# Two interleaved streams in a selective scan, skip terms stored in column order, and a reordered start of a neighbourhood attention

**Profile.** One profiled execution on the slowest core, in us unless ns is written; L12 is line 12 of the kernel. 1 busy time (PEld: TensorE's weight loads), 2 busy tenths in 40 slices (PEclk: granted clock), 3 DMA queues, 4 the chain that ended last, 5 costly groups with the idle time before them and its releaser, 6 DMA issues. The chain is left out here.

```text
span 4179.6 us, 73566 instructions
## 1 busy us (share of the span) xinstructions
PE 3919.2 (94%) x25466; PEld 3010.7 (72%) x25466; DVE 3167.0 (76%) x7667; ACT 2743.9 (66%) x6175; POOL 1220.1 (29%) x1283
## 2 busy tenths in 40 slices
PE   7999997999999999999999999978899977889899
PEld 5777775899888998899988999955566643333347
DVE  5888886777777777777777777769466668887775
ACT  4777775677776777767777666659343457766643
POOL 2444543000020000200002000034134458887753
PEclk8999998999999999999999999999899976778789
DMA  6766651000010000100001000032243335554446
GB/s 181 187 176 172 177 161 41 17 22 23 14 49 19 26 19 21 41 23 22 23 17 44 9 11 9 9 95 84 91 143 135 130 127 178 172 166 155 144 156 212
DMA packets 284588, 365.84 MB, mean 88 GB/s; under 512 B 38842, under 2 KB 169914, under 8 KB 283450
## 3 DMA queue, kind: packets, MB, share of 16 engines
q1 hardware_dynamic: 270346, 343.83, 27.1%
q0 software_dynamic: 12288, 16.92, 1.5%
q10 hardware_dynamic: 1584, 0.40, 0.1%
HBM read 192.80 MB, written 115.34 MB: 74 GB/s over the span
## 5 line engine op out<-in xcount | busy, mean ns | idle before, releaser
L917 ACT ACTIVATE l_ph<-l_T 128x512 fp32r<-128x512 f32 x1024 | 611.7, 597 | 549.7 <-PE l_T L822 549.7
L1034 DVE TENSOR_TENSOR l_pl<-l_T,l_ph 128x512 fp32r<-128x512 f32 x1024 | 707.6, 691 | 274.8 <-ACT l_ph L917 274.1
L1023 DVE CUSTOM_DVE_ANT_0 l_pr<-l_S,l_zero 128x512 f32<-128x512 f32 x1024 | 705.0, 689 | 74.8 <-PE l_S L745 11.9
L922 ACT ACTIVATE l_pr<-l_pr,l_st 128x512 f32<-128x512 f32 x1024 | 731.6, 715 | 1.1 <-DVE l_st L1029 1.0
L834 PE MATMUL l_O<-l_ph,l_vh 128*128 128x256 f32 x2048 | 661.6, 323 | 12.3 <-DVE l_pl L1034 12.1
L822 PE MATMUL l_T<-l_ident,l_pr 128*128 128x128 f32 x4096 | 613.2, 272 | 0.0
L822 PEld LDWEIGHTS l_T<-l_ident,l_pr 128*128 128x128 f32 x4096 | 508.0, 140 | 136.5 <-issue 0.2
L835 PE MATMUL l_O<-l_ph,l_vl 128*128 128x256 f32 x2048 | 577.9, 282 | 0.0
L836 PE MATMUL l_O<-l_pl,l_vh 128*128 128x256 f32 x2048 | 576.9, 282 | 0.0
L1066 POOL TENSOR_TENSOR l_xs<-l_xs,l_bob 128x128 f32<-128x128 f32 x128 | 57.3, 460 | 1644.0 <-DMA l_xs<-x 1642.6
L743 PE MATMUL l_S<-l_kh,l_qh 128*128 128x512 f32 x1024 | 416.9, 407 | 0.3 <-DVE l_kl L983 0.2
(11 more groups left out here) (259 smaller groups left out, 8138.3 us busy)
## 6 DMA issues: line engine op xcount, KB each, us to landing
l3b_u<-ub SPq DMA_DIRECT2D x128, 512.0 KB, 3.9
l_kq<-l_hl SPq DMA_DIRECT2D x372, 128.0 KB, 3.3
zs<-l_tmp SPq DMA_DIRECT2D x64, 256.0 KB, 2.2
ub<-l3a_u SPq DMA_DIRECT2D x32, 512.0 KB, 3.1
l3b_z<-zs SPq DMA_DIRECT2D x64, 256.0 KB, 3.6
yz<-l3b_z SPq DMA_DIRECT2D x64, 256.0 KB, 3.3
l3b_dt<-yz SPq DMA_DIRECT2D x32, 512.0 KB, 4.1
l_vg<-vs SPq DMA_DIRECT2D x256, 55.0 KB
```

Of the source, the lines that this page charges most:

```text
L917: e.activation(ph[:, i, :], psT[:, i, :], ACT.Copy).then_inc(p_hi, 1)
L922: e.activation(pr[:, s, es], pr[:, s, es], ACT.Exp, bias=st[:, s, 9:10], scale=SC, accum_out=st[:, s, 10 + k:11 + k]).then_inc(exped, 1)
L1023: e.tensor_tensor_reduce(pr[:, s, ks], psS[:, bk, :], zero[:].broadcast_to([128, 512]), 1.0, -3.0e38, ALU.add, ALU.max, st[:, s, kc:kc + 1 ...
L1034: e.tensor_tensor(pl[:, i, :], psT[:, i, :], f32(ph[:, i, :]), ALU.subtract).then_inc(p_lo, 1)
```

**Old kernel.**

| | before |
|---|---|
| median of three runs | 4184.15 us (4175.96 to 4184.82) |
| the profiled execution's own time | 4181.7 us |
| its span | 4179.6 us |
| PE / DVE / ACT / POOL busy | 94% / 76% / 66% / 29% |
| 3404 to 4044 us (scan): POOL busy | 329.5 us in L2019 alone |
| 3400 to 3500 us: PE busy, clock | 56.8%, 0.50 |
| 3600 to 3700 us: PE / DVE / POOL busy, clock | 88% / 90% / 80%, 0.85 |
| 3800 to 3900 us: PE / DVE / POOL busy, clock | 91% / 75% / 66%, 0.79 |

**Reference program.**

```python
# layer 0: 7x7 neighbourhood, 4 heads
scores = einsum('bxyhd,bxyklhd->bxyhkl', q, kwin) + bias
out = einsum('bxyhkl,bxyklhd->bxyhd', softmax(scores), vwin) @ proj_w + proj_b
x = out * gate + x
# layer 3: 256 inner channels, four directions
xb = silu(depthwise3x3(x @ Win_x) + conv_b)
xs = stack([xf, xf[..., ::-1], xt, xt[..., ::-1]])    # rows, rows reversed, columns, columns reversed
for t in range(4096):                                 # every direction of every image
    xc = exp(delta[t] * A) * xc + delta[t] * u[t] * B[t]
    y[t] = xc * C[t]
y = y + u * D
y = y0 + rev(y1) + turn(y2) + turn(rev(y3))           # back in pixel order
out = norm(y * silu(z)) @ Wout
```

**Modification.** Units of directions 0 and 2 form a stream P, those of 1 and 3 a stream Q that follows eight units behind, and the two alternate. Direction 2 is written to a tile `columns`; GpSimd adds direction 3 to it and writes the sum turned into pixel order. In `convolve`, GpSimd copies the skip terms of images 2 and 3 turned and reversed out of `acc` as the last image is worked on, and sync stores them; `scan` loads them back, so that TensorE reads them straight. u is loaded by unit instead of by pair, and `dtwide` holds two images instead of four. In layer 0 three biases are issued ahead of the copies, the keys of block 1 are copied from GpSimd's queue, and TensorE's first projection in the loop comes after the first scores.

```diff
 # layer 0
-            bias(0)
-            stack(0)
-            stack(1, ("k",))
+            for k in range(3):
+                bias(k)
+            stack(e, w, 0)
             keep_v(0)
             keep_v(1)
-            stack(1, ("q",), q1_in)
+            stack(e, w, 1, ("q",))
             fetch(3)
-            bias(1)
             bring(0)
-            bias(2)
...
 # layer 0, gpsimd
             bring(0)
+            stack(e, w, 1, ("k",), k1_in)
...
 # layer 0, tensor: jobs(0) behind score(0, ...)
-                for what, G in jobs(n):
-                    project(what, G)
+                if n:
+                    for what, G in jobs(n):
+                        project(what, G)
...
 # convolve, sync
+                if g > N - 8 and g <= N:
+                    c0 = (g - 1) % 8
+                    for h in range(2):
+                        w.wait_ge(skip_t, 2 * c0 + h + 1)
+                        e.dma_start(at[h, :, 512 * (7 - c0):512 * (7 - c0) + 512], sk[:, h, :]).then_inc(skip_out[h], 16)
...
 # convolve, gpsimd, after the addition to acc
+                    if b == NI - 1:
+                        w.wait_ge(skipped, 2 * g + h + 1)
...
+                        e.tensor_copy(sk[:, h, ::-1].rearrange("p (w h) -> p w h", h=64), o).then_inc(skip_t, 1)
...
 # scan
-        tU = P.sb("du", [128, 3, 512]); U = P.sb("u", [128, 4, 1024]); dtwide = [128, NI, 1024]
+        tU = P.sb("du", [128, 4, 512]); U = P.sb("u", [128, 6, 512]); dtwide = [128, 2, 1024]
+        columns = P.sb("columns", [128, TOK])
+        order_P = [("P", i) for i in range(16 * NI * 2)]
+        order_Q = [("Q", i) for i in range(16 * NI * 2)]
+        units = order_P[:8] + [x for pair in zip(order_P[8:], order_Q) for x in pair] + order_Q[-8:]
+        at = {x: m for m, x in enumerate(units)}
         def unit(m):
-            return m // 64, m // 32 % 2, m // 8 % 4, m % 8
+            s, i = units[m]
+            return i // 32, i // 16 % 2, 2 * (i // 8 % 2) + (s == "Q"), i % 8
...
 # scan, tensor: the sum of a finished half
-                    e.matmul(psd[:, use["X", j] % 2, :], ident[:], part(acc[:, k % 2, :], k // 2, c), start=False, stop=True).then_inc(X_full, 1)
+                    if k >= 4:
+                        w.wait_ge(skips_in[k % 2], 64)
+                    e.matmul(psd[:, use["X", j] % 2, :], ident[:], part(acc[:, k % 2, :], k // 2 % 2, c), start=False, stop=True).then_inc(X_full, 1)
-                    e.matmul(X, ident[:], part(planes[:, k % 2, 1, :], 2, c), start=False, stop=False)
+                    e.matmul(X, ident[:], part(planes[:, k % 2, 1, :], 0, c), start=False, stop=False)
...
 # scan, vector: direction 2
+                    else:
+                        E = part(columns[:], 0, c)
+                        if k:
+                            w.wait_ge(added, 16 * k - c)
...
 # scan, gpsimd: the addition comes ahead of the product, which runs two units ahead
+            for T in range(-2, M + 1):
+                m = T - 1
+                if 0 <= m < M and unit(m)[2] % 2:
...
+                        o = part(planes[:, k % 2, 1, :], 3, c)
+                        e.tensor_tensor(o, part(columns[:], 1, c).rearrange("p (w h) -> p w h", h=64), E.rearrange("p (w h) -> p w h", h=64), ALU.add).then_inc(added, 1)
+                m = T + 2
+                if m < M:
...
+                    if m >= 4:
+                        w.wait_ge(scanned, m - 1)
+                        w.wait_ge(c_done, m - 3)
```

More of the change, by code:

```diff
@@ L114, in layer0 @@
         xn_in, kq_in, v_out = P.slots("xn_in", 3), P.slots("kq_in", 4), P.slots("v_out", 4)
-        q1_in = P.sem("q1_in")
+        k1_in = P.sem("k1_in")
         vg_in, xs_in, y_out = P.slots("vg_in", 5), P.slots("xs_in", 7), P.slots("y_out", 3)
@@ L177, in near, with stack @@
             return [x for x in (G - 1, G, G + 1) if x >= 0 and x // 8 == G // 8]
+        def stack(e, w, G, what=("q", "k"), landed=None):
+            for x in what:
+                emptied(w, (x, G))
+            if G >= 3:
+                w.wait_ge(S_full, 16 * (G - 3) + 16)
+            halves = hl[:, G % 2].rearrange("p u j n -> p (u j) n")
+            q_at, k_at = G % 3, 3 + G % 8
+            to = slice(q_at if "q" in what else k_at, k_at + 1 if "k" in what else q_at + 1, k_at - q_at)
+            for h in range(4):
+                hs = slice(32 * h, 32 * h + 32)
+                for k, (q_part, k_part) in enumerate(((0, 2), (1, 2), (0, 3))):
+                    part = slice(q_part if "q" in what else k_part, k_part + 1 if "k" in what else q_part + 1, k_part - q_part)
+                    e.dma_start(f32(kq[32 * k:32 * k + 32, h, to, :]), f32(halves[hs, part, :])).then_inc(landed or kq_in[G % 4], 16)
         def sync(e):
@@ L191, in bias @@
                 e.dma_start(bm[:, 4 * k:4 * k + 4, :], io["rpbx"][4 * k:4 * k + 4].rearrange("k p n -> p k n")).then_inc(bias_in[k], 16)
[L193 to L206, removed]
             def keep_v(G):
@@ L249, in sync @@
                     if what == "q":
-                        stack(G)
+                        stack(e, w, G)
                     elif what == "v":
@@ L330, in score @@
                 for x in near(G):
-                    w.wait_ge(kq_in[x % 4], 192 * (x // 4 + 1))
-                if G == 1:
-                    w.wait_ge(q1_in, 192)
+                    if x == 1:
+                        w.wait_ge(k1_in, 192)
+                    if x != 1 or G == 1:
+                        w.wait_ge(kq_in[x % 4], 192 * (x // 4 + 1))
                 e.matmul(psS[:, u % 3, 0:308], kq[:, h, G % 3, 128 * i4:128 * i4 + 128], kimg[:, h, kr:kr + 14, kc:kc + 22],
@@ L382, in tensor @@
                         e.matmul(psF[:, 128:256], ot[:, n % 2, :], wp[:], start=True, stop=True).then_inc(Y_full, 1)
+                if n == 0:
+                    for what, G in jobs(n):
+                        project(what, G)
                 if 0 <= n - 3 < N:
@@ L1407, in turned, with convolve @@
     return t if d < 2 else t.rearrange("p (w h) -> p w h", h=64)
-def convolve(nc, x3t, zs, ub, K, V):
+def convolve(nc, x3t, zs, ub, at, K, V):
     with ExitStack() as ctx:
@@ L1418, in convolve @@
         dl = P.sb("dl", [28, 512])
+        sk = xr
         U = P.sb("u", [128, 2, 3, 512])
@@ L1432, in convolve @@
         x_in, d_out, z_out, u_out = P.slots("x_in", 2), P.slots("d_out", 2), P.slots("z_out", 3), P.slots("u_out", 3)
+        skip_out = P.slots("skip_out", 2)
         full, D_full, B_full = P.sem("full"), P.sem("D_full"), P.sem("B_full")
@@ L1440, in convolve @@
         padded, tapped, parts, D_free, d_done, times_B = (P.sem(n) for n in ("padded", "tapped", "parts", "D_free", "d_done", "times_B"))
-        skip_v, skipped = P.sem("skip_v"), P.sem("skipped")
+        skip_v, skipped, skip_t = P.sem("skip_v"), P.sem("skipped"), P.sem("skip_t")
         use = {}
@@ L1497, in sync @@
                 w.wait_ge(u_out[s], 16 * len(range(s, N, 3)))
+            for s in range(2):
+                w.wait_ge(skip_out[s], 128)
             w.wait_ge(K.turned_out[0], 64)
@@ L1676, in gpsimd, with scan @@
                         e.tensor_tensor(o, o, turned(dv[:], b), ALU.add).then_inc(skipped, 1)
+                    if b == NI - 1:
+                        w.wait_ge(skipped, 2 * g + h + 1)
+                        if ch:
+                            w.wait_ge(skip_out[h], 16 * ch)
+                        else:
+                            w.wait_ge(padded, N)
+                        e.tensor_copy(sk[:, h, ::-1].rearrange("p (w h) -> p w h", h=64), o).then_inc(skip_t, 1)
         P.run(sync, tensor, scalar, vector, gpsimd)
-def scan(nc, io, zs, yz, ub, out, K):
+def scan(nc, io, zs, yz, ub, at_columns, out, K):
     with ExitStack() as ctx:
@@ L1688, in scan @@
         ident = P.sb("ident", [128, 128])
-        tT, tU, tE, tZ = P.sb("dt", [128, 2 * B, 512]), P.sb("du", [128, 3, 512]), P.sb("E", [128, 3, 512]), P.sb("z", [128, 4, 512])
-        U = P.sb("u", [128, 4, 1024])
-        dtwide, selwide = P.sb("dtwide", [128, NI, 1024], F32R), P.sb("selwide", [128, NI, 128], F32R)
+        tT, tU, tE, tZ = P.sb("dt", [128, 2 * B, 512]), P.sb("du", [128, 4, 512]), P.sb("E", [128, 3, 512]), P.sb("z", [128, 4, 512])
+        U = P.sb("u", [128, 6, 512])
+        columns = P.sb("columns", [128, TOK])
+        dtwide, selwide = P.sb("dtwide", [128, 2, 1024], F32R), P.sb("selwide", [128, NI, 128], F32R)
         wo, gw, gc = P.sb("wo", [128, 2, 128]), P.sb("gw", [128, 2, 128]), P.sb("gc", [128, 2, 128])
@@ L1702, in y_of @@
             return tT[:, s:s + 2, :]
-        ident_in, wide_in, u_in, z_in, y_out = P.sem("ident_in"), P.sem("wide_in"), P.slots("u_in", 4), P.slots("z_in", 4), P.slots("y_out", 4)
+        ident_in, wide_in, u_in, z_in, y_out = P.sem("ident_in"), P.sem("wide_in"), P.slots("u_in", 6), P.slots("z_in", 4), P.slots("y_out", 4)
+        skips_in = P.slots("skips_in", 2)
         weights, y_in, o_out = P.sem("weights"), P.slots("y_in", B), P.slots("o_out", 3)
```

(96 more changed lines are left out.)

**After the run.** New time over old: 0.9843, so faster.

| | before | after |
|---|---|---|
| median of four runs | 4180.06 us | 4112.92 us |
| ratio to before, 95% interval | 1 | 0.9843 (0.9822 to 0.9863) |
| profiled execution's own time / span | 4181.7 / 4179.6 us | 4114.4 / 4112.3 us |
| last output of layer 1 | 2758.1 us | 2750.2 us |
| convolution, first to last `dm` | 434.8 us | 439.7 us |

The last row is for 3404 to 4044 us before and 3404 to 3988 us after. The span fell by 67.3 us: 7.9 ahead of the convolution, 55.2 in the scan and 10.7 in the drain, the stretch behind the last scan, less 4.9 given back in the convolution and 1.6 at its border with the scan.

The account below looks back on a forecast made before the run. The prediction took VectorE's 2.13 us a unit to bound the scan, with GpSimd just under it. It summed 4184 - 45 (scan) - 7 (layer 0) + 3 (copies' tail) = 4135 us, range 4105 to 4170.

Parts of the forecast that it names:

- Interleaving spreads GpSimd's load: In the scan, alternating the two kinds of unit evens GpSimd to about 1.94 us a unit, just under VectorE's 2.13.
- VectorE sat idle 70 us ahead of the gates, until TensorE had finished the sum: In the scan, VectorE was said to wait 70 us before the gates for TensorE's three-part sum.
- About 0.5 us of TensorE off each of 64 sums: In the scan, both turned terms become straight reads, sparing TensorE about 0.5 us a sum, most in the second half.
- The scan: 45 us forecast: The 256-unit scan falls from about 634 to 589 us, at 2.2 us a unit in the first half, 2.4 in the second.
- A tail of some 3 us: In the convolution, the skip-term copies lie under its matmuls except for a tail costing some 3 us.
- Layer 0: 7 us forecast: At layer 0's start, moving twelve key copies to another queue and issuing biases first starts what follows about 7 us earlier.
- The rival, a lower clock of TensorE: In the scan, less TensorE work lowers its clock to 0.65, stretching the stage to 660 us, kernel 4206; slower: chance 0.04.

**Why the prediction was right in its total, and where its steps missed.**

The forecast was 4135 us in a range of 4105 to 4170, and 4112.9 us were measured. The main cause of the gain is that TensorE reads all terms of the three-part sum straight, so that VectorE waits less for the sum ahead of each gate. With the same matmuls reading straight in the kernel before, in one stream and with the old layer 0 (it leaves the tiles in their old order, so that its sums mix pixels, but the amount of work is the same), the kernel took 4119.5 us against 4180.3, a ratio of 0.9854 (0.9839 to 0.9869), where the whole change has 0.9843. VectorE's wait ahead of the gates fell by 46.6 us there and the scan by 46.5. The rest is smaller: the new layer 0 and the two streams gave some 6 and 9 us more, and the copies of the skip terms took 6.5 back.

The total lies in the range partly by luck. The forecast gain was 49 us from a start of 4184 us, the measured one 67 from 4180, and the steps missed in both directions.

- **"Interleaving spreads GpSimd's load"** was named first as a source of the scan's gain. This step failed. The two streams alone gave a ratio of 0.9992 (0.9983 to 1.0002); in their trace the scan was 7.3 us shorter and the drain (from the last scan to the end) 3.0 longer. GpSimd did need 2.59 us a unit for eight units at a time. But VectorE, with the gates and their waits in between, itself took 2.57 and 2.44 us a unit in directions 1 and 3, counted from scan to scan over the whole stage, so GpSimd fell behind only a little. VectorE's scans waited 15.0 us for it in all, and an end of that wait was all there was to win; the number stood in the scan's row of the trace before. The streams took that wait to 2.0 us and added 5.8 us for the shared columns tile and some waits for decays and for an older store. With the straight sums in place they are worth 8.7 us of scan (577.4 against 568.7).
- **"VectorE sat idle 70 us ahead of the gates, until TensorE had finished the sum"** was the right place. That wait fell to 21.4 us.
- **"About 0.5 us of TensorE off each of 64 sums"** was mis-sized, the term that matters most. It came from means of 1036 and 808 ns, but these average over two levels of clock. At full clock a turned pair of matmuls takes 1.88 us and a straight one 1.02, so each turned term costs 0.86 us; all sums had one and half of them two, which makes 1.3 us a sum at full clock (0.86 + 0.43). With the clock as it was, the three lines of the sum took TensorE 301 us before and 228 after (120.8 + 93.9 + 86.6 against 84.6 + 76.0 + 67.6, scan and drain), 1.1 us less a sum. That is most of what TensorE was spared: its busy time in the scan fell from 530 to 463 us.
- **The scan: 45 us forecast, 55.2 measured**, from 623.9 to 568.7 us. The forecast started from 634 us, 10 too many, mostly since it took 2.7 us a unit for the second half, where the trace has 2.64 from scan to scan. It came near because one source was counted that gave little and the other at under half its price.
- **The drain was left out.** The last eight sums stand in it, ahead of the output's matmuls on the same engine. It fell from 133.3 to 122.6 us, and by as much (to 122.4) with the straight sums alone.
- **"A tail of some 3 us" for the skip copies** was too little: the convolution gave back 4.9 us and its border with the scan 1.6. The copies take 1.37 us each on GpSimd, sixteen times, and beside them VectorE's instructions grow longer (below). Against that they spare a turned read in 32 sums: with no skip copies the scan and the drain took 29 us more and the convolution 7 us less. That kernel took 4142.5 us in all, 29.6 more than the changed one; 10 of these lie ahead of the convolution, where the two do not differ, and stay open.
- **Layer 0: 7 us forecast.** Alone it gave a ratio of 0.9986 (0.9976 to 0.9995), some 6 us. That the traces before and after show 7.9 us ahead of the convolution is no closer measure: layer 1's last output came at 2750.3 to 2758.1 us in three traces with the old layer 0 and at 2750.2 to 2760.2 in three with the new one.
- **The rival, a lower clock of TensorE**, did not come: 0.74 was granted over the scan before and after, though PE was busy for 67 us less.

**What to carry to other kernels.**

Price a gain of balance by the waits that the imbalance causes, not by the difference of the loads: here an engine that needed 2.59 us a unit for eight units at a time held its reader up by 15 us in a stage of 624, since that reader was itself slow there, waiting for sums. Take the price of an access pattern from a stretch in which the clock is constant, since a mean over two clocks halved it here. Where an identity matmul sums tiles and another engine waits for it in program order, let an engine that has slack write them in the order in which they will be read.

**What the runs showed of the hardware.**

- A matmul pair that reads 512 f32 columns at a step of 256 bytes takes 1.88 us at a granted clock of 1.00 (2.4 GHz) and 1.91 us at 0.50 (1.2 GHz); read straight, it takes 1.02 and 1.90 us. The turned read gains nothing from the higher clock.
- GpSimd pays nothing for a turned write: 1305 ns with it, 1297 without, for 128x512 f32.
- Beside GpSimd's copies in the convolution's last image, VectorE's three-operand instructions (two tiles and a scalar) with both tiles in SBUF grew. The groups before, 3298 to 3408 us:

```profile
L1624 DVE SCALAR_TENSOR_TENSOR l3a_u<-l_xb,l_ct,l3a_u 128x512 f32<-128x512 f32 x15 | 13.2, 883 | 0.5
L1622 DVE SCALAR_TENSOR_TENSOR l3a_u<-l_xb,l_ct,l3a_u 128x512 f32<-128x512 f32 x15 | 11.9, 793 | 0.5
...
L1620 DVE SCALAR_TENSOR_TENSOR l3a_u<-l_xb,l_ct,l3a_c 128x512 f32<-128x512 f32 x15 | 11.1, 739 | 35.5 <-PE l3a_c L1505 35.3
L1640 DVE SCALAR_TENSOR_TENSOR l3a_dm<-l3a_dh,l_mk,l3a_dl 28x512 fp32r<-28x512 f32 x9 | 6.7, 739 | 0.3
```

and after, 3290 to 3406 us:

```profile
L1635 DVE SCALAR_TENSOR_TENSOR l3a_u<-l_xb,l_ct,l3a_u 128x512 f32<-128x512 f32 x15 | 17.7, 1179 | 0.5
L1653 DVE SCALAR_TENSOR_TENSOR l3a_dm<-l3a_dh,l_mk,l3a_dl 28x512 fp32r<-28x512 f32 x9 | 16.5, 1834 | 0.3
L1637 DVE SCALAR_TENSOR_TENSOR l3a_u<-l_xb,l_ct,l3a_u 128x512 f32<-128x512 f32 x15 | 15.9, 1062 | 0.5
...
L1633 DVE SCALAR_TENSOR_TENSOR l3a_u<-l_xb,l_ct,l3a_c 128x512 f32<-128x512 f32 x15 | 11.0, 735 | 24.6 <-PE l3a_c L1518 20.9 <-DMA ub<-l3a_u 3.7
```

  Together these are 18 us more of VectorE, where the one with an input in PSUM, the convolution's sum `l3a_c` (L1620, now L1633), stayed at 739 and 735 ns. The Trainium skill (SBUF — State Buffer, Who interferes with whom) says that a VectorE instruction with two SBUF inputs contends with a GpSimd instruction that reads SBUF, and one with a single SBUF input does not. The trace agrees: `dm` went from 739 to 1834 ns. With the changed kernel less the copies, their stores and their loads the three groups are back near the old times (811, 893 and 739 ns), and the convolution takes 432.6 us in place of 439.7. The copies and their stores were not taken out one by one, so that GpSimd's reads alone cause it rests on the skill's rule.
